# The attention loops of ScalarE, VectorE, GpSimd and SyncE, written out for all sixteen units

### What is the reference?

```python
# x: (2, 1024, 512); 32 query heads of 16, 8 groups of keys and values
q = x @ Wq + bq
k = x @ Wk + bk
v = x @ Wv + bv
...
scores = einsum('bhqd,bhkd->bhqk', q, k) / sqrt(16.0)
probs = softmax(scores, axis=-1)
out = einsum('bhqk,bhkd->bhqd', probs, v)
...
x = layernorm(x + (out @ Wo + bo))
x = layernorm(x + moe(x))
```

### What was edited?

In the programs of SyncE, GpSimd and ScalarE, `by_units` (a loop over units 1 to 12) gives way to a Python loop that writes out each unit with constants; in VectorE's program the device loop over units 1 to 13 becomes a Python loop. The work, its order on each engine, the buffers and the semaphores stay.

```diff
@@ attend_sync, attend_pool, attend_scalar
-            by_units(sp, emit)
+            for u in range(UNITS):
+                emit(u, u % 3, u // 3)
...
-            by_units(pool, emit)
+            for u in range(UNITS):
+                emit(u, u % 3, u // 3)
...
-            by_units(act, emit)
+            for u in range(UNITS):
+                emit(u, u % 3, u // 3)
@@ attend_vector
-            with dve.Fori(1, UNITS - 2) as u:
+            for u in range(1, UNITS - 2):
                 maxima(2 * u + 1, 1)
                 maxima(2 * u + 2, 0)
```

### What did one profiled run look like?

The page is one execution under the profiler, slowest core; times in us unless marked ns, Lnnn a source line. Parts: engine busy times, 40 slices in busy tenths (PEclk is TensorE's granted clock), DMA queues, the critical chain, the costliest instruction groups (busy, mean ns, idle before and its releaser), DMA issues.

```text
span 1485.0 us, 33739 instructions
## 1 busy us (share of the span) xinstructions
PE 1389.4 (94%) x13433; PEld 686.3 (46%) x13433; DVE 852.6 (57%) x985; ACT 658.1 (44%) x1293; POOL 212.8 (14%) x381
## 2 busy tenths in 40 slices
PE   7898999999999999999999979899999999999990
PEld 4444444434434443444443334334444378877870
DVE  3377888878888888888886236725242111111114
ACT  2224777767777777777777522101000011011112
POOL 1102400000000000000003241000000113333320
PEclk9999999999999999999999998999999999999995
DMA  5436201111101111101132275302101079999957
GB/s 183 120 91 209 50 22 33 43 39 41 43 12 42 43 44 37 43 25 28 47 100 69 66 264 192 129 2 84 67 18 57 22 274 344 337 330 336 324 143 234
DMA packets 92022, 170.28 MB, mean 115 GB/s; under 512 B 10464, under 2 KB 32096, under 8 KB 90864
## 3 DMA queue, kind: packets, MB, share of 16 engines
q1 hardware_dynamic: 79216, 138.84, 29.5%
q0 software_dynamic: 5696, 12.78, 3.9%
q10 hardware_dynamic: 6976, 16.78, 2.9%
HBM read 128.19 MB, written 39.78 MB: 113 GB/s over the span
## 4 chain that ended last, share of the span: by engine, by line
PE 81%; issue 6%; DVE 4%; ACT 3%; DMA 3%; POOL 1%; SPq 1%; ACTq 0%; POOLq 0%; DVEq 0%
PE pair L761 14%; PE pair L778 13%; PE pair L714 13%; PE pair L1499 11%; PE pair L1239 10%; PE pair L1259 6%; PE pair L1509 5%; PE pair L458 4%; ACT probs L860 2%; PE pair L939 2%; PE pair L439 1%; DVE rowmax L836 1%; DMA f_in<-total 1%; ACT o_sb L850 1%; PE pair L1488 1%
## 5 line engine op out<-in xcount | busy, mean ns | idle before, releaser
L836 DVE TENSOR_REDUCE rowmax<-pair 128x1 f32<-128x1024 f32 x512 | 603.4, 1218 | 92.4 <-PE pair L714 76.1
L860 ACT ACTIVATE probs<-pair 128x512 f32<-128x512 f32 x1024 | 536.1, 602 | 171.9 <-PE pair L778 167.5
L778 PE MATMUL pair<-Qa,Ka 99*32 99x512 bf16 x4096 | 408.4, 382 | 10.6 <-ACT probs L860 8.6
L714 PE MATMUL pair<-Ka,Qa 96*32 96x512 bf16 x3904 | 393.4, 382 | 0.0
L761 PE MATMUL pair<-probs,V_unit 128*32 128x512 f32 x2048 | 267.9, 597 | 6.0 <-ACT probs L860 2.4
L778 PEld LDWEIGHTS pair<-Qa,Ka 99*32 99x32 bf16 x4096 | 116.6, 97 | 173.8 <-ACT probs L860 90.8
L714 PEld LDWEIGHTS pair<-Ka,Qa 96*32 96x32 bf16 x3904 | 111.0, 97 | 176.5 <-DVE rowmax L836 81.8
L1239 PE MATMUL pair<-sx,wsgu 128*128 128x512 f32 (+1 forms) x384 | 175.2, 612 | 4.3 <-DVE s_hid L1331 4.1
L1499 PEld LDWEIGHTS pair<-xgT,wgu 128*128 128x128 f32 (+1 forms) x1536 | 162.7, 183 | 16.8 <-issue 15.3
L1499 PE MATMUL pair<-xgT,wgu 128*128 128x96 f32 (+1 forms) x1536 | 162.4, 265 | 1.2 <-ACT xgT L1533 1.2
L1239 PEld LDWEIGHTS pair<-sx,wsgu 128*128 128x128 f32 (+1 forms) x384 | 69.9, 186 | 100.1 <-issue 95.0
(11 more groups left out here) (151 smaller groups left out, 891.8 us busy)
## 6 DMA issues: line engine op xcount, KB each, us to landing
wgu<-in_L_ffn_w_gate_up SPq DMA_DIRECT2D x32, 1408.0 KB, 10.5
wd<-in_L_ffn_w_down SPq DMA_DIRECT2D x32, 512.0 KB, 5.2
o_raw<-o_sb SPq DMA_DIRECT2D x32, 256.0 KB, 2.1
q_parts<-qk_split SPq DMA_DIRECT2D x48, 128.0 KB
Qa<-q_parts SPq DMA_DIRECT2D x32, 192.0 KB
wd<-in_L_ffn_w_down SPq DMA_DIRECT2D x32, 192.0 KB, 7.3
x_in<-in_L_attn_hidden_state SPq DMA_DIRECT2D x4, 1024.0 KB, 6.9
Qa<-q_parts SPq DMA_DIRECT2D x32, 128.0 KB
```

The source lines that it names most:

```text
L714: mm = nc.tensor.matmul(pair[n % 2][c:c + 32, half * 512:(half + 1) * 512], Qa[buf][0:KR, qb, h, qt * P + c:qt * P + c + 32], Ka[buf][0:KR ...
L778: mm = nc.tensor.matmul(bank(4 + (buf + n) % 3)[c:c + 32, :], Ka[buf][0:KM, kt * P + c:kt * P + c + 32], Qa[buf][0:KM, qb, h, :], start=Tr ...
L836: nc.vector.tensor_reduce(rowmax[qb][:, n:n + 1], tile[:], AX.X, ALU.max).then_inc(s_reduced, 1)
L860: nc.scalar.activation(probs[s % 2][:, h, :], bank(4 + (buf + n) % 3), ACT.Exp).then_inc(exp_done, 1)
```

### How fast was the old version?

| | before |
|---|---|
| time, median of 3 runs | 1490.91 us (1490.23 to 1491.71) |
| the profiled execution: its time, its span | 1486.81 us, 1485.0 us |
| mean granted TensorE clock | 0.972 of full speed |
| PE busy | 1389.4 us, 94% of the span, 13433 matmuls |
| DVE busy | 852.6 us, 57% |
| ACT busy | 658.1 us, 44% |
| POOL busy | 212.8 us, 14% |
| DMA traffic | 170.28 MB, mean 115 GB/s |
| attention stage, by the copies of its outputs | first at 154.4 us, last at 838.3 us |

### Did it help?

Faster: a run takes 0.98% less time than it did.

| | before | after |
|---|---|---|
| time, median | 1490.57 us (4 runs, 1489.93 to 1491.71) | 1475.83 us (4 runs, 1475.45 to 1477.05) |
| ratio, 95% interval | | 0.9902 (0.9885 to 0.9919) |
| profiled execution: time, span | 1486.81 us, 1485.0 us | 1475.70 us, 1473.9 us |
| mean granted TensorE clock | 0.972 | 0.976 |
| PE busy | 1389.4 us | 1384.6 us |

The kernel is faster by 14.7 us, where 9 were forecast. No engine has less work: only the gaps went, and some of TensorE's work went faster. In 25 further runs the time of before spreads from 1485.72 to 1493.52 us around a median of 1490.36, and only two of them are shorter than the profiled execution (1486.81 us).

The account below looks back on a forecast made before the run. The prediction took TensorE to bound the attention stage, losing 8.0 to 9.6 us at ScalarE's three branches. About 9 us off 1490.9 us gave 1482.0 us, in a range of 1478.5 to 1486.0 us.

Parts of the forecast that it names:

- TensorE is the limit and has no slack to give the time back: Attention stage: TensorE has a product to issue nearly all the time, others wait for it; nothing later gives lost time back.
- The other engines' branches count for nothing: Attention stage: VectorE, GpSimd and SyncE branch too, but TensorE's only long waits go to ScalarE; nothing counted for them.
- Straight code costs ScalarE nothing in this stage: Before unit 13, where ScalarE leaves the loop for written-out units, its gap is the ordinary 0.54 us.
- The strongest way to the other side: Fetching longer programs: one 1.6 us ScalarE pause per newly written unit, twelve, adds 19 us, about 1501 us; slower: 0.04.
- The branches cost 8.0 to 9.6 us: ScalarE's three branches, before units 4, 7 and 10: TensorE waited 8.1 us for exponentials, a value product 1.5 us more.

### Why was the prediction wrong: the mechanism held, the price of a branch was too low?

The forecast took 9 us off and gave 1482.0 us; the measured time was 1475.83 us, 14.7 us less than before.

**The main cause.** The gain is ScalarE's alone, and it comes from its three taken branches back to the loop's head (ahead of units 4, 7 and 10 of attention's 16). At each, ScalarE pauses twice, TensorE stands still for its exponentials, and then in most cases runs at half clock for some us. With only ScalarE's program written out the kernel took 1475.97 us, against 1475.83 with all four; with the other three written out and ScalarE's loop kept it took 1490.36 us, against 1490.36 of the kernel before on the same chip. With one branch in place of three (two passes of six units) it took 1481.23 us, so 9.1 us went with two branches. Traces of two executions with all three branches show 9.9 us lost to the pauses and 2.5 us to the lower clock in one, 9.4 and 5.3 us in the other.

**TensorE is the limit and has no slack to give the time back: right.** ScalarE copies two outputs for each unit, and their distance shows the stage's pace. In the profile after, outputs are copied every 21.6 us from 177 to 718 us. Before, that distance was lengthened at the three branches and nothing made up for it.

**The other engines' branches count for nothing: right.** Writing out VectorE's loop over single units and the loops of GpSimd and SyncE changed the time by a ratio of 1.0003 (0.9989 to 1.0017).

**Straight code costs ScalarE nothing in this stage: right.** Written out, it goes from unit 3 to unit 4 without a gap; the 0.54 us that the prediction read as the gap at such a place lies two exponentials ahead of the new unit, and another behind the second. The strongest way to the other side, a pause in each newly written unit, did not occur.

**The branches cost 8.0 to 9.6 us: the step that failed.** This was the sum of TensorE's named waits for the exponentials, 8.1 us ahead of transposed scores and 1.5 us ahead of value products, taken for the whole price. For the pauses it was nearly right: up to the first output copied behind each branch the profile before lost 3.28, 3.34 and 3.27 us, 9.9 us in all. That the upper end comes so near is in part luck, as the value products still wait, for 2.3 us, in the kernel after. What the step put at nothing, without a reason, is that TensorE is slower when it starts again. Behind the first branch its groups of four matmuls took 0.65 us in place of 0.39, with a granted clock of 0.66 from 309 to 314 us, and that cost 1.55 us more; behind the second it cost 0.93 us, behind the third nothing. In another execution with ScalarE's loop kept, the slow stretches cost 1.69, 1.17 and 2.46 us, 5.3 us in all. With matmuls of no use put into the gaps, and the pauses of ScalarE as they were, the clock stayed at 1.00 behind all three branches in the trace and the kernel fell to 1487.3 us, where before took 1490.36. So about 3.1 us of the 14.4 us that stood between before and ScalarE written out on that chip (1490.36 - 1475.97) are shown to be the clock. The Trainium skill, in "TensorE: Matmul & The Clock Gate", Part 1, says that TensorE's clock is either half or full, by how busy the engine has been; the trace agrees, with starts of groups 0.43 us apart and then 0.22.

A wait is an idle gap, and the list of waits shows only gaps. A stretch in which TensorE is busy at half its rate is in no row of that list; it is in the durations of equal matmuls and in the granted clock by window.

**One place was read for three.** The branch that the forecast's timeline came from, the one ahead of unit 10, was the only one with no slow stretch behind it in that execution. In another execution with the same ScalarE loop the clock was 0.53 for 7 us at this very place, where it had been 1.00. The profiled execution, at 1486.81 us, was also one of the shorter ones of a kernel whose runs took 1485.72 to 1493.52 us, and a price read from it was taken off a median of 1490.91.

**What stays open.** With the gaps filled the kernel is still 11.3 us above the one with ScalarE written out (1487.3 - 1475.97), and its trace shows 9.3 us of that at the branches. In the two profiled executions (1488.11 and 1476.62 us) the other 2 us lie outside the stage: 1.1 us ahead of the first copied output and 1.0 us behind the last. No edit touches these parts, and behind the last copied output the six profiled executions took from 646.7 to 650.0 us, so single traces can't settle 2 us. How far the clock falls also differs from run to run; what decides it was not tried.

**Why a branch costs 3.3 us.** At each branch of before, three packets of code came in on an instruction queue, about 2.2 us apart, and ScalarE went on about 1.7 us behind each of the first two; with the other three engines written out and ScalarE's loop kept there were three again, and with ScalarE alone written out there is one packet in the same stretch and no pause. The Trainium skill, in "Runtime: NRT & Kernel Launch", section "Instruction fetch mechanics", says that a taken branch whose target is outside the code now held has to wait for a fetch of it. The trace agrees, with pauses of 2.06 and 1.66 us where ScalarE has none once it is written out. That the fetch makes the pause was not tried by itself; it rests on these times and on the pauses coming and going with the branch. Why there are two pauses is not shown.

### What carries over to other kernels?

Count the taken branches of the engine that feeds the bottleneck, not the loops, and look in the trace for the pause at each: three branches of ScalarE cost 14.4 us here, while VectorE's loop, with a branch for each unit, cost nothing. Slack need not be why, as VectorE showed no pause at all: its idle time ahead of the maxima was 80.5 us with the loop and 81.3 us without it, ScalarE being written out in both. Why its branch is free was not tried; its loop body is one unit, ScalarE's was three. Where TensorE stands still for gaps like these (1.0 and 1.6 us close together), add to them what the granted clock takes behind it, and look at each such place, not at one. Where code must stay in a loop, longer bodies with fewer passes give back most of it: two passes in place of four gave 9.1 of the 14.4 us.

### What did the runs show of the hardware that was not expected?

- A branch of ScalarE pauses it twice, not once: at the first branch 2.06 us before the first exponential and 1.66 us after it, with a packet of code 1.7 us ahead of the end of each pause; with one branch in place of three it was 2.05 and 1.65 us there.
- Two gaps of TensorE of 1.03 and 1.64 us, with little work between them, were followed by a stretch at half clock in some executions and not in others: at the branch ahead of unit 10 the clock was 1.00 in one trace and 0.53 in another. The traces of the three kernels that leave such gaps empty (before, the other three engines written out, one branch in place of three) have seven branches; six of them had it, at a cost of 0.9 to 2.5 us.
- Useless matmuls in TensorE's gaps made the kernel faster (ratio 0.9976, interval 0.996 to 0.9991): 120 more of them, and 3.1 us less.
